# Layer 2 scatters its edge rows by relation with the row number of their aggregate; the dense stage gathers aggregates in that order and multiplies there

## The chip, the cores and the metric

One core of a Trainium2 chip runs the whole program in one launch. The metric is the device time of a launch in microseconds. The kernel is written in Bass: each engine has its own list of instructions, in the order in which the code gives them, and waits only where the code waits on a semaphore.

## The reference

Two graph networks on 100,000 nodes of 64 features and 25,000 edges (src, dst), sorted by dst, each edge with one of 32 relations. The second network has one 64 x 64 matrix per relation.

```
def sage_conv(x, src, dst, Wl, Wr, b):
    agg = segment_sum(x[src], dst); deg = segment_sum(1, dst)
    return agg / clip(deg, 1) @ Wl.T + x @ Wr.T + b
h0 = relu(batchnorm(sage_conv(x, ...Wl0, Wr0, b0)))          # 64 -> 128
h2 = relu(batchnorm(sage_conv(h0, ...Wl1, Wr1, b1))) + h0    # 128 -> 128
x1 = layernorm(x + sage_conv(h2, ...Wl2, Wr2, b2))           # 128 -> 64
rel_weight = einsum('rb,bio->rio', coeff, basis)             # 32 x 64 x 64
msg = x1[src] @ rel_weight[edge_type]
out = segment_sum(msg, dst) / max(in_degree, 1) + x1 @ self_weight + bias
return layernorm(x1 + out)
```

## The kernel before

There are 49 groups of 512 edges (4 tiles of 128), E_GROUPS, and 196 tiles of 512 nodes (195 and a short one), so each group of edges goes with four dense tiles. Sorted by relation and padded to whole tiles for each relation, the edges make 57 groups (R_GROUPS). Only nodes with incoming edges have an aggregate; its row lies in agg0, agg1 or agg2 at the place of the node's last edge, and slot_idx says for each edge the row of its source node's aggregate, or the zero row. The program is a sequence of stages, each with its own buffers and with a barrier at its end:

- order, layout: edge tables, weights, relation matrices to HBM.
- sums (lines 708 to 1195): GpSimd gathers x at src and at dst for each edge (indirect DMAs of 128 rows, L837 and L849). TensorE sums runs of equal dst (L277, L284), looks for the slots (L891), and forms the Gram matrix of all nodes from dense tiles xd (L902). The relation tables use the PSUM tile pRel in between (counts, places, relations).
- layer1 (L1200 on): for each dense tile two transposes (L1310), a copy with bias on VectorE (L1430), a store of the result to xT_dense, H0 = W0 x (L1317, L1318), ReLU on ScalarE, the next product (L1324) and its statistics on VectorE (L1435). Beside it, per group, the edge rows: gathers of agg0 (L1295), their own h0, and messages, summed to agg1.
- bn1 (L1464 on): the same products for rows at dst, for statistics; GpSimd does nothing there.
- layer2 (L1897 on): GpSimd gathers agg1 by slot_idx (L1979), TensorE makes messages and u = x + Wr2 h2 + b2 for the source rows (u_src) and the target rows (u_dst); agg2 is stored.
- dense (L2133 on): class DenseRows runs the 196 node tiles to their final output: second (L1728), first (L1720, L1721), third (L1738, L1742) on TensorE. Beside it, for each group of edges, GpSimd gathers agg2 (L2176), VectorE adds u_src and normalises to x1 (L2230 to L2249), and GpSimd scatters x1 to its place by relation, x1_by_rel (L2186).
- relations (L2272 on): for each of the 57 groups, load x1 rows, gather weights (L2315), transpose (L2326), copy (L2357), multiply (L2336), copy (L2369), store to msg_by_rel.
- final (L2377 on): gathers messages back in order of dst, sums them and overwrites the output rows of nodes with incoming edges.

The order around the change is set by the queues: each engine's code is a function group(g, slot, turn) called in a loop, and buffers of RING = 4 groups (or 2) with semaphores tie them. A DMA's queue is that of the engine that issues it: SyncE for plain loads and stores, ScalarE for some, GpSimd for all indirect ones.

## Time and profile before

| | |
|---|---|
| median of 3 runs | 3346.35 us (3343.78 to 3351.64) |
| profiled execution | 3362.46 us, span 3360.7 us |
| TensorE busy | 2871.0 us, 85% |
| VectorE, ScalarE, GpSimd busy | 2075.6, 1198.7, 1703.7 us |
| mean HBM traffic | 140 GB/s |

The rows shown further down have their columns in this way. In the table by stage, each row gives the stretch (us from the span's start), its length, and per engine the busy time with the count of instructions in brackets (PE TensorE, PEld its weight loads, DVE VectorE, ACT ScalarE, POOL GpSimd), then the granted clock of TensorE as a share of full speed (1.00 is 2.4 GHz, 0.50 is 1.2), the mean busy share of the 16 DMA engines, and GB/s. A row in order of time has its start, its duration, engine, line, operation, result<-operands, shape and how many equal ones stand together; brackets at its end hold the idle time ahead of it and what ended that. A float32 product appears as two passes, a transpose as one.

### The profile page before, as it was taken

What the parts mean: (1) busy time and instruction counts of PE and PEld (TensorE: products, weight loads), DVE (VectorE), ACT (ScalarE), POOL (GpSimd) and SP (SyncE); (2) the same over time, 40 slices, a digit from 0 to 9 for tenths busy, and PEclk for the clock granted to TensorE, in tenths of its full rate; (3) what the DMA queues carried; (4) which work ended last, traced back from release to release, by engine and by line L of the source; (5) the groups of instructions that cost most, each with busy time, mean ns of one, the idle gap of its engine ahead of it and who ended that gap; (6) DMA issues with size and microseconds to landing.
All of it is one profiled execution on the core that took longest, in us unless ns stands there. A gap on an engine that the chain in (4) does not pass through costs nothing. (4 is left out here: it accounts for less than half of the span.)

```text
span 3360.7 us, 62805 instructions
## 1 busy us (share of the span) xinstructions
PE 2871.0 (85%) x15525; PEld 2312.2 (69%) x15525; DVE 2075.6 (62%) x7078; ACT 1198.7 (36%) x4822; POOL 1703.7 (51%) x1743
## 2 busy tenths in 40 slices
PE   3889998799999989967889989999999766777676
PEld 1887898677777744436777767777777555666665
DVE  2547556466666633345565668888888613777776
ACT  0000000255555544421222258888888611000000
POOL 1777777333333200033444245555555475777776
PEclk9789888799999999988998989999999855555555
DMA  4566566588888756668999854444444243222222
GB/s 155 143 153 163 132 175 153 122 183 186 187 185 188 172 167 193 193 142 206 225 215 210 213 98 102 102 101 102 100 103 101 71 131 99 69 73 74 74 74 54
DMA packets 567673, 469.46 MB, mean 140 GB/s; under 512 B 241569, under 2 KB 461737, under 8 KB 566595
## 3 DMA queue, kind: packets, MB, share of 16 engines
q1 hardware_dynamic: 410193, 365.07, 35.9%
q0 software_dynamic: 53824, 60.41, 16.5%
q10 hardware_dynamic: 103536, 42.79, 5.1%
q14 instruction: 95, 0.78, 0.1%
q8 instruction: 25, 0.41, 0.1%
HBM read 299.14 MB, written 170.09 MB: 140 GB/s over the span
## 5 line engine op out<-in xcount | busy, mean ns | idle before, releaser
L1979 POOL DMA_INDIRECT layer_A<-agg,slot_idx x196 | 193.6, 988 | 551.4 <-POOLq L111 315.1
L1295 POOL DMA_INDIRECT layer_Z<-agg,layer_idx x196 | 187.3, 955 | 344.4 <-DMA layer_Z<-x_src 296.7
L277 PE MATMUL final_run_sums<-final_M,final_run_R 128*128 128x64 f32 x980 | 220.5, 422 | 147.4 <-DMA final_M<-msg_by_rel,final_idx 143.2
L2186 POOL DMA_INDIRECT x_by_rel<-dense_x,rel_pos x196 | 194.0, 990 | 272.2 <-DVE dense_x L2249 223.5
L277 PEld LDWEIGHTS final_run_sums<-final_M,final_run_R 128*128 128x128 f32 x980 | 212.8, 331 | 160.2 <-issue 157.0
L1435 DVE BATCH_NORM_STATS2 statD<-layer_pH 128x512 f32 (+1 forms) x196 | 136.6, 697 | 194.0 <-PE layer_pH L1324 194.0
L1742 PEld LDWEIGHTS dense_pU<-U_h,dense_dh 128*128 128x128 f32 x1568 | 237.3, 191 | 20.7
L2176 POOL DMA_INDIRECT dense_A<-agg,slot_idx x196 | 191.9, 979 | 101.5 <-issue 59.4
L837 POOL DMA_INDIRECT sums_xs<-in_x,sums_src_i x196 | 209.9, 1071 | 60.1 <-issue 59.8
L1738 PE MATMUL dense_pU<-U_x,dense_xT 128*128 128x256 f32 (+1 forms) x784 | 234.8, 381 | 5.2 <-DVE dense_dh L1829 5.2
L1742 PE MATMUL dense_pU<-U_h,dense_dh 128*128 128x128 f32 x1568 | 239.0, 275 | 0.0
L2434 POOL DMA_INDIRECT final_M<-msg_by_rel,final_idx x196 | 204.3, 1042 | 68.3 <-issue 45.7
L849 POOL DMA_INDIRECT sums_Z<-in_x,sums_dst_i x196 | 203.1, 1036 | 59.8 <-issue 59.8
L2443 POOL DMA_INDIRECT out<-final_o,final_idx x196 | 196.1, 1001 | 71.1 <-issue 59.1
L1728 PE MATMUL dense_dH<-dense_dh,dense_Wr1s 128*128 128x512 f32 x392 | 202.2, 598 | 14.6 <-ACT dense_dh L1773 14.6
L1324 PE MATMUL layer_pH<-layer_h0d,Wr1T 128*128 128x512 f32 x392 | 199.7, 591 | 0.5 <-DVE statD L1435 0.4
L873 ACT ACT_TABLE_LOAD x1 | 1.3, 1283 | 548.0 <-DVE sums_Z L297 548.0
L1779 ACT ACTIVATE dense_sq<-dense_pU 128x64 f32<-128x64 f32 (+1 forms) x784 | 164.3, 224 | 76.2 <-issue 63.8
L1779 ACT ACTIVATE dense_sq<-dense_y 128x64 f32<-128x64 f32 (+1 forms) x784 | 189.3, 252 | 0.0
L277 PE MATMUL sums_run_sums<-sums_xs,sums_run_R 128*128 128x65 f32 x980 | 136.1, 301 | 47.5 <-DMA sums_xs<-in_x,sums_src_i 44.6
L1839 DVE SCALAR_TENSOR_TENSOR dense_y<-dense_pU,dense_small,biasC_row 128x64 f32<-128x64 f32 (+1 forms) x784 | 168.4, 277 | 6.9
L277 PEld LDWEIGHTS sums_run_sums<-sums_xs,sums_run_R 128*128 128x128 f32 x980 | 132.0, 218 | 51.2 <-issue 38.8
(366 smaller groups left out, 7402.5 us busy)
## 6 DMA issues: line engine op xcount, KB each, us to landing
layer_run_dst_tile<-dst_flat SPq DMA_DIRECT2D x98, 256.0 KB
h_dst<-bn_h SPq DMA_DIRECT2D x98, 256.0 KB
sums_xd<-in_x SPq DMA_DIRECT2D x195, 128.0 KB
layer_xd<-in_x SPq DMA_DIRECT2D x195, 128.0 KB
xT_dense<-layer_xT SPq DMA_DIRECT2D x195, 128.0 KB
out<-dense_o SPq DMA_DIRECT2D x195, 128.0 KB
dense_xT<-xT_dense ACTq DMA_DIRECT2D x179, 128.0 KB
sums_run_dst_tile<-dst_flat SPq DMA_DIRECT2D x49, 256.0 KB
```

What stands on the lines that cost most here:

```text
L277: eng.matmul(self.place(slot, j), self.R[:, slot, self.FIRST[i] + j - i, :], message(i), start=j == 0 and i == 0, stop=False)
L837: eng.indirect_dma_start(xs[:, slot, j, 0:IN], None, x, bass.IndirectOffsetOnAxis(ap=src_i[:, t:t + 1], axis=0))\
L849: eng.indirect_dma_start(Z[:, slot, j, 0:IN], None, x, bass.IndirectOffsetOnAxis(ap=dst_i[:, t:t + 1], axis=0))\
L1324: eng.matmul(pH1[:, 0:w], Wr1T[:], h0d[:, slot % 2, 0:w], start=True, stop=True).then_inc(d_h1, 1)
L1728: eng.matmul(self.pH1[:, slot % 2, 0:w], self.Wr1s[:], self.h0[:, slot % 4, 0:w], start=True, stop=True)\
L1738: eng.matmul(bank[:, h * 256:(h + 1) * 256], self.xT[:, slot, h * p:(h + 1) * p], U_x[:], start=True, stop=False)
L1742: ins = eng.matmul(bank[:, q * P:(q + 1) * P], self.h2[:, slot % 2, (2 * k + h) * p:(2 * k + h + 1) * p], U_h[:], start=False, stop=k == 1)
L1779: ins = eng.activation(junk[0:p, slot % 2, q, :], rows[:, q, :], ACT.Square, accum_out=sums[0:p, slot % 4, q:q + 1])
L1979: eng.indirect_dma_start(A[:, slot, j, :], None, agg1, bass.IndirectOffsetOnAxis(ap=slot_idx[:, t:t + 1], axis=0))\
L2186: eng.indirect_dma_start(x1_by_rel, bass.IndirectOffsetOnAxis(ap=rel_pos[:, t:t + 1], axis=0), x1[:, slot, j, :], None).then_inc(scattered ...
L2434: eng.indirect_dma_start(M[:, slot, j, :], None, msg_by_rel, bass.IndirectOffsetOnAxis(ap=idx[:, slot, 0, j:j + 1], axis=0))\
L2443: eng.indirect_dma_start(out, bass.IndirectOffsetOnAxis(ap=idx[:, slot, 1, j:j + 1], axis=0), o[:, slot, j, :], None, bounds_check=N_NODES ...
```

## The change

In layer 2, the edge rows u are no longer stored in order of dst (u_src) for the dense stage. GpSimd scatters them by relation, u_by_rel, each with a 65th number, the row of its aggregate. The dense stage loads tiles of this table in relation order, gathers agg2 by the number in it, normalises, and multiplies by the relation's matrix; its result goes to msg_by_rel. The relation stage is gone. The weights (rel_W, 114 gathers) stay in SBUF and are gathered in bn1, as are agg1's rows for the first 24 groups of layer 2 (A_pre, 96 gathers). The dense stage thus has 57 groups of relation rows beside its 49 groups of node tiles. PSUM has eight banks: H0 and H1 of the dense stage have one each instead of two, to make room for pR. The transposes of x for dense tiles, their copy and the store of xT_dense go from layer 1 to sums, where xd is loaded anyway; the copy is ScalarE's, on a bank of pRel. Layer 1 loads xT_dense and has two H0 banks.

```
 sums, TensorE
                     for h in range(2):
                         rows = xd[0:p, slot % DRING, h, :]
-                        ins = eng.matmul(pGram[:, 0:P + 1], rows[:, 0:P], rows, start=False, stop=last and h == 1)
+                        eng.matmul(pGram[:, 0:P + 1], rows[:, 0:P], rows, start=False, stop=last and h == 1)
+                    eng.wait_ge(d_xT, d + 1)
+                    for h in range(2):
+                        ins = eng.transpose(pXT[:, h * p:(h + 1) * p], xd[0:p, slot % DRING, h, 0:P], ident[0:p, 0:p])
                     ins.then_inc(d_free, 1)
 sums, ScalarE
+                def copy_dense(g, j):
+                    d, w = g * J + j, 2 * rows_of(g * J + j)
+                    eng.wait_ge(d_free, DRING + d + 1)
+                    eng.wait_ge(xT_stored[j], 16 * g + 16)
+                    eng.activation(xT[:, j, 0:w], pXT[:, 0:w], ACT.Identity, bias=b2_pair[:]).then_inc(d_xT, 1)
+                    eng.wait_ge(d_xT, d + 2)
+                    eng.dma_start(at(xT_dense, d)[:, 0:w], xT[:, j, 0:w]).then_inc(xT_stored[j], 16)
 layer1, TensorE
                         if not isinstance(d, int) or d + 2 <= D_GROUPS:
-                            transpose_dense(d + 2, *later(slot * J + j, turn, 2, DRING))
-                        if not isinstance(d, int) or d + 1 <= D_GROUPS:
-                            first_dense(d + 1, slot * J + j + 1)
+                            first_dense(d + 2, *later(slot * J + j, turn, 2, DRING))
                         second_dense(d, slot * J + j)
 bn1, GpSimd
+                for n in range(R_TILES // 2):
+                    eng.indirect_dma_start(rel_W[:, n, :], None, weight_rows,
+                                           bass.IndirectOffsetOnAxis(ap=weight_row[:, n:n + 1], axis=0))\
+                        .then_inc(w_got, 16)
+                for t in range(PRE * J):
+                    eng.indirect_dma_start(A_pre[:, t, :], None, agg1,
+                                           bass.IndirectOffsetOnAxis(ap=slot_idx[:, t:t + 1], axis=0)).then_inc(a_got, 16)
 DenseRows
-                eng.wait_ge(self.h0_ready, d + 1)
-                bank = self.pH0[:, slot % 2]
+                eng.wait_ge(self.h0_ready, d + 2)
+                bank = self.pH0
...
                 eng.wait_ge(self.h0_ready, d + 3)
-                eng.wait_ge(self.h2_ready, d + 1)
-                eng.matmul(self.pH1[:, slot % 2, 0:w], self.Wr1s[:], self.h0[:, slot % 4, 0:w], start=True, stop=True)\
+                eng.wait_ge(self.h2_ready, d + 2)
+                eng.matmul(self.pH1[:, 0:w], self.Wr1s[:], self.h0[:, slot % 4, 0:w], start=True, stop=True)\
 layer2, GpSimd
+                def put_slots(h):
+                    slot = h % RING
+                    if h >= RING:
+                        eng.wait_ge(scattered[slot], 16 * J * (h // RING))
+                    eng.tensor_copy(ue[:, slot, :, OUT:].bitcast(I32), slot_idx[:, h * J:(h + 1) * J].unsqueeze(2))\
+                        .then_inc(s_slot, 1)
+                def scatter(h):
+                    slot = h % RING
+                    eng.wait_ge(s_slot, h + 1)
+                    eng.wait_ge(s_u, h + 1)
...
+                        eng.indirect_dma_start(u_by_rel, bass.IndirectOffsetOnAxis(ap=rel_pos[:, t:t + 1], axis=0),
+                                               ue[:, slot, j, :], None).then_inc(scattered[slot], 16)
+                for h in range(PRE, PRE + RING):
+                    gather(h)
...
                 for h in range(E_GROUPS):
-                    gather(h)
+                    if PRE < h and h + RING - 1 < E_GROUPS:
+                        gather(h + RING - 1)
+                    scatter(h)
+                    if h + 2 < E_GROUPS:
+                        put_slots(h + 2)
 dense, TensorE
+                def turn_rows(m, slot):
+                    eng.wait_ge(e_x1, m + 1)
+                    eng.wait_ge(c_M, m + 1)
+                    for h in range(2):
+                        ins = eng.transpose(pT[:, h * P:(h + 1) * P], x1[:, slot, 2 * h:2 * h + 2, :], ident[:])
+                    ins.then_inc(s_T, 1)
+                def products(m, slot):
+                    eng.wait_ge(c_T, m + 1)
+                    for h in range(2):
+                        for k in range(2):
+                            half = slice(k * IN, (k + 1) * IN)
+                            ins = eng.matmul(pR[:, k, h * OUT:(h + 1) * OUT], x1T[half, slot % 2, h * P:(h + 1) * P],
+                                             rel_W[half, 2 * m + h, :], start=True, stop=True)
+                    ins.then_inc(s_M, 1)
 dense, all engines
+            def groups(eng, group, finish):
+                for m in range(RING):
+                    group(m, m, 0)
+                loop_from(eng, RING, E_GROUPS - 5, RING, group)
+                for m in range(E_GROUPS - 5, E_GROUPS):
+                    group(m, m % RING, m // RING)
+                finish()
+                for m in range(E_GROUPS, R_GROUPS + 2):
+                    group(m, m % RING, m // RING)
```

What this does to the order on the engines, at three places. TensorE in layer 1 before, one tile: the run sums of the group (layer_run_sums), the transposes of a coming tile, its H0, and the product for the statistics.

```order
L202 MATMUL layer_run_sums<-layer_msg,layer_run_S 128x128
L206 MATMUL layer_run_sums<-layer_run_kept,layer_run_Q 128x128
L1308 REGISTER_ALU
L1310 MATMUL layer_pXT<-ident,layer_xd 128x128 x2
L1317 MATMUL layer_pH<-layer_xT,W_top 128x256
L1318 MATMUL layer_pH<-layer_xT,W_bot 128x256
L1324 MATMUL layer_pH<-layer_h0d,Wr1T 128x512
```

The same tile now:

```order
L202 MATMUL layer_run_sums<-layer_msg,layer_run_S 128x128
L205 REGISTER_ALU
L206 MATMUL layer_run_sums<-layer_run_kept,layer_run_Q 128x128
L1332 REGISTER_ALU
L1334 MATMUL layer_pH<-layer_xT,W_top 128x256
L1335 MATMUL layer_pH<-layer_xT,W_bot 128x256
L1341 MATMUL layer_pH<-layer_h0d,Wr1T 128x512
```

The two transposes are gone from between the run sums and H0; H0 is now that of the tile two ahead.

TensorE in dense now, one group of relation rows beside two of its four tiles (dense_pR holds the transposed rows and the messages, rel_W the weights); before, the rows with pR weren't there and the others stood in the same order.

```order
L1748 MATMUL dense_dH<-dense_dh,dense_Wr1s 128x512
L1740 MATMUL dense_dH<-dense_xT,W_top 128x256
L1741 MATMUL dense_dH<-dense_xT,W_bot 128x256
L1758 MATMUL dense_pU<-U_x,dense_xT 128x256
L1762 MATMUL dense_pU<-U_h,dense_dh 128x128 x2
L1758 MATMUL dense_pU<-U_x,dense_xT 128x256
L1762 MATMUL dense_pU<-U_h,dense_dh 128x128 x2
L2268 MATMUL dense_pR<-ident,dense_x 128x128 x2
L1748 MATMUL dense_dH<-dense_dh,dense_Wr1s 128x512
```

After the next tile stand the four products with rel_W. On VectorE the message copy (L2357) comes ahead of the edge rows at the start of a group:

```order
L1871 TENSOR_TENSOR dense_o<-dense_y,dense_small 128x256
L2357 COPY dense_msg<-dense_pR 128x2x2x64
L2330 TENSOR_TENSOR dense_A<-dense_ue,dense_A 128x256
L2333 BN_STATS dense_stats<-dense_A 128x6 x4
L2339 BN_AGGR dense_mv<-dense_stats 128x2 x4
L1849 SCALAR_TENSOR_TENSOR dense_dh<-dense_dH,dense_shift,dense_dh 128x512
```

Before, the same place read:

```order
L1851 TENSOR_TENSOR dense_o<-dense_y,dense_small 128x256
L2230 TENSOR_TENSOR dense_ue<-dense_ue,dense_A 128x256
L2233 BN_STATS dense_stats<-dense_ue 128x6 x4
L2239 BN_AGGR dense_mv<-dense_stats 128x2 x4
L1829 SCALAR_TENSOR_TENSOR dense_dh<-dense_dH,dense_shift,dense_dh 128x512
```

The residual (the last row) that frees the H1 bank thus has one instruction more ahead of it.

GpSimd in layer 2 now, around group 25, where gathers begin again between the scatters; before, this stage had only the gathers layer_A, 196 in a row.

```order
L2015 DMA u_by_rel<-layer_ue,rel_pos 29184x65 x4
L2005 COPY layer_ue<-slot_idx 128x4
L1996 DMA layer_A<-agg,slot_idx 128x128 x4
L2015 DMA u_by_rel<-layer_ue,rel_pos 29184x65 x4
L2005 COPY layer_ue<-slot_idx 128x4
```

The engine issues eight indirect DMAs a group there, and each scatter's wait stands ahead of the next group's gathers.

## Rows read from the trace of the kernel before

**Rows 1.** Busy time by stage: us, then each engine's busy us.

```profile
core 0: us, PE busy (x) PEld busy (x) DVE busy (x) ACT busy (x) POOL busy (x), PEclk, DMA share, GB/s
67.00:614.00 547.00, 477.44 (x3444) 453.92 (x3444) 317.42 (x955) 1.49 (x2) 414.23 (x398) 0.88 0.60 149
614.00:1188.00 574.00, 556.49 (x2842) 412.06 (x2842) 349.55 (x736) 292.75 (x490) 201.00 (x244) 0.98 0.79 179
1188.00:1474.00 286.00, 262.58 (x882) 131.26 (x882) 103.28 (x170) 126.98 (x197) 0.00 (x0) 0.97 0.60 180
1474.00:1946.00 472.00, 398.26 (x2548) 331.57 (x2548) 264.95 (x687) 101.67 (x147) 193.63 (x196) 0.89 0.87 204
1946.00:2670.00 724.00, 690.50 (x3534) 552.32 (x3534) 600.25 (x2507) 608.95 (x3773) 385.85 (x392) 0.98 0.46 98
2670.00:2821.00 151.00, 99.09 (x570) 70.97 (x570) 24.22 (x57) 21.89 (x57) 107.82 (x114) 0.50 0.45 124
```

**Rows 2.** The page's costliest groups: GpSimd gathers, busy and mean ns, idle.

```profile
L1979 POOL DMA_INDIRECT layer_A<-agg,slot_idx x196 | 193.6, 988 | 551.4 <-POOLq L111 315.1
...
L837 POOL DMA_INDIRECT sums_xs<-in_x,sums_src_i x196 | 209.9, 1071 | 60.1 <-issue 59.8
```

**Rows 3.** Order of time in sums, TensorE: start us, us, what.

```profile
302.69 1.95 PE L891 MATMUL sums_pTab<-sums_rise,sums_reached 98*128 98x129 f32 x16
310.29 1.95 PE L891 MATMUL sums_pTab<-sums_rise,sums_reached 98*128 98x129 f32 x16
```

**Rows 4.** Order of time in bn1, TensorE, two groups apart.

```profile
1441.60 0.60 PE L1520 MATMUL bn_pZ<-ident,bn_Z 128*128 128x128 f32 x4
1452.41 0.66 PE L1520 MATMUL bn_pZ<-ident,bn_Z 128*128 128x128 f32 x4
```

**Rows 5.** DMA queues in bn1, 1200 to 1440 us: packets, MB, share.

```profile
q1 hardware_dynamic: 65226, 45.71, 64.0%
```

**Rows 6.** Order of time at the end of layer 2, TensorE.

```profile
1916.40 2.42 PE L277 MATMUL layer_run_sums<-layer_msg,layer_run_R 128*128 128x64 f32 x20 [0.31 <-DVE layer_msg L2103]
1924.05 2.42 PE L277 MATMUL layer_run_sums<-layer_msg,layer_run_R 128*128 128x64 f32 x20 [0.27 <-DVE layer_msg L2103]
```

**Rows 7.** DMA queues, 1520 to 1900 us, then 2000 to 2640 us.

```profile
DMA packets 59887, 82.62 MB, mean 217 GB/s; under 512 B 8708, under 2 KB 35719, under 8 KB 59883
q0 software_dynamic: 5282, 10.80, 30.6%
...
q0 software_dynamic: 11464, 11.75, 19.0%
```

**Rows 8.** Order of time in dense, TensorE and VectorE, a group's start.

```profile
2290.34 1.02 PE L1728 MATMUL dense_dH<-dense_dh,dense_Wr1s 128*128 128x512 f32 x2
2291.81 0.41 DVE L2230 TENSOR_TENSOR dense_ue<-dense_ue,dense_A 128x256 f32<-128x256 f32 x1
2293.32 0.72 DVE L1829 SCALAR_TENSOR_TENSOR dense_dh<-dense_dH,dense_shift,dense_dh 128x512 f32<-128x512 f32 x1
2293.82 1.02 PE L1728 MATMUL dense_dH<-dense_dh,dense_Wr1s 128*128 128x512 f32 x2
```

**Rows 9.** Order of time in layer 1, one tile's transposes.

```profile
1167.82 0.38 PE L1310 MATMUL layer_pXT<-ident,layer_xd 128*128 128x128 f32 x2
1168.04 0.60 PE L1317 MATMUL layer_pH<-layer_xT,W_top 128*128 128x256 f32 x2
1168.24 0.48 DVE L1430 TENSOR_SCALAR layer_xT<-layer_pXT,b_pair 128x256 f32<-128x256 f32 x1
```

**Rows 10.** Order of time at dense's end and in relations.

```profile
2663.17 0.43 DVE L1851 TENSOR_TENSOR dense_o<-dense_y,dense_small 40x256 f32<-40x256 f32 x1
...
2811.40 1.12 PE L2336 MATMUL relations_pM<-relations_W,relations_xrT 64*128 64x64 f32 x8 [0.73 <-DMA relations_W<-rel_weights,relations_idx]
...
2818.18 0.42 DVE L2369 COPY relations_msg<-relations_pM 128x256 f32<-128x256 f32 x1 [2.74 <-PE relations_pM L2336]
```

**Rows 11.** The chain that ended last, a gather's landing.

```profile
2868.82 2.88 DMA final_M<-msg_by_rel,final_idx
```

More of the change, by code:

```diff
@@ L2035, in _ @@
                 third(0, 0)
-                loop(eng, LAST, RING, group)
+                for g in range(PRE):
+                    group(g, g % RING, g // RING)
+                loop_from(eng, PRE, LAST, RING, lambda g, slot, turn: group(g, slot, turn, False))
                 group(LAST, LAST % RING, LAST // RING)
@@ L2127, in _ @@
                 sum_e(0, 0, 0)
-                loop(eng, LAST, RING, group)
+                for g in range(RING):
+                    group(g, g, 0)
+                loop_from(eng, RING, LAST, RING, group)
                 group(LAST, LAST % RING, LAST // RING)
+        early.close()
         with ExitStack() as ctx:
@@ L2146, in _, with tiles, has @@
+            def tiles(m):
+                return range(PER) if not isinstance(m, int) or m < E_GROUPS else range(0)
+            def has(m):
+                return not isinstance(m, int) or 0 <= m < R_GROUPS
             @block.sync
             def _(eng):
[L2148 to L2156 removed]
@@ new lines, in group @@
+                def group(m, slot, turn):
+                    if tiles(m):
+                        dense.stores(eng, m, slot)
+                    if has(m + 3) and (not isinstance(m, int) or m > 0):
+                        eng.wait_ge(e_x1, m)
+                        load_e(m + 3, (slot + 3) % RING)
+                    if has(m - 2):
+                        eng.wait_ge(c_M, m)
+                        eng.dma_start(at(msg_tiles, m - 2), msg[:, slot % 2]).then_inc(m_stored[slot % 2], 16)
@@ L2197, in _ @@
+                for m in range(RING):
+                    gather(m, m, 0)
+                loop_from(eng, RING, R_GROUPS - 1, RING, gather)
+                m = R_GROUPS - 1
+                gather(m, m % RING, m // RING)
             @block.tensor
             def _(eng):
[L2199 to L2201 removed]
+                def turn_rows(m, slot):
[4 more added lines that the diff above has]
+                    ins.then_inc(s_T, 1)
@@ new lines, in products, with group @@
+                def products(m, slot):
+                    eng.wait_ge(c_T, m + 1)
+                    for h in range(2):
+                        for k in range(2):
[3 more added lines that the diff above has]
+                    ins.then_inc(s_M, 1)
+                def group(m, slot, turn):
+                    for j in tiles(m):
+                        dense.tensor(eng, PER * m + j, PER * slot + j)
+                        if j == 0 and has(m - 1):
+                            turn_rows(m - 1, (slot + 3) % RING)
+                        if j == 1 and has(m - 1):
+                            products(m - 1, slot + 3)
+                    if not tiles(m) and has(m - 1):
+                        turn_rows(m - 1, (slot + 3) % RING)
+                        products(m - 1, slot + 3)
@@ new lines, in root, with group @@
+                def root(m, slot):
+                    eng.wait_ge(e_var, m + 1)
+                    eng.activation(rstd[:, slot, 0, :], mv[:, slot, :, 1], ACT.Sqrt).then_inc(e_std, 1)
+                def group(m, slot, turn):
+                    for j in tiles(m):
+                        if j == 1 and has(m - 1):
+                            copy(m - 1, slot + 3)
+                        if j == 2 and has(m):
+                            root(m, slot)
+                        dense.scalar(eng, PER * m + j, PER * slot + j)
+                    if not tiles(m):
+                        if has(m - 1):
+                            copy(m - 1, slot + 3)
+                        if has(m):
+                            root(m, slot)
@@ L2375, in gnn_program @@
+                dense.start_vector(eng)
+                groups(eng, group, lambda: dense.finish_vector(eng))
         RING = 4
```

404 lines of the change are left out of this document (148 added, 256 removed).

## The prediction

> **What bounds the kernel now.** I read the page's slices first, then a table by stage, then in each stage the order of time of one group, and the DMA queues where a stage moves much data. The table [rows 1] shows five of the stages that the change touches and the relation stage; what follows them (final, the last 540 us of the span) is untouched. The reader is to see that no engine bounds the whole.
> - sums, 547 us: GpSimd issues 392 gathers at about 1.05 us, with 0.30 us between two [rows 2], which is 530 us. TensorE, once behind, passes a group of 512 edges in 7.6 us [rows 3], and waits for gathers otherwise: its granted clock is 0.88 of full, so between its levels.
> - layer 1, 574 us: TensorE is busy in 556 of them [rows 1]. It is the bound.
> - bn1, 286 us: TensorE again, but close to the transfers: two groups take 10.81 us [rows 4], 5.4 each. SyncE's queue alone holds 64% of the DMA engines [rows 5].
> - layer 2, 472 us: 9.4 us a group on average, though TensorE passes one in 7.65 us at the end, where no more loads run [rows 6]. In the middle the DMA engines move 217 GB/s [rows 7] at a share of 0.87 [rows 1]: DMA is the bound.
> - dense, 724 us: TensorE busy 690, VectorE 600, ScalarE 609 [rows 1]. One tile takes 3.48 us on TensorE [rows 8], a group of four 13.9.
> - relations, 151 us at half clock, 57 groups of a chain between engines.
>
> **The change part by part.** All in the profiled execution's own time: span 3360.7, run 3362.46 us.
>
> *Dense transposes from layer 1 to sums.* Layer 1 loses two transposes for each of 196 tiles. Their busy time is 0.38 us, but the next product starts 0.22 us after them [rows 9]: a pipelined engine gives back the spacing, not the busy time. 196 x 0.22 = -43 us. The price by busy time would be -75. VectorE's copy (0.48 us) and the stores leave too; both lay beside TensorE, so nothing more. Next late would be the path over statistics, 0.70 us for each tile against a new slot of 2.2 us: it fits.
> In sums TensorE gets 4 x 0.22 = 0.9 us a group, and one bank in which tile, copy and tile alternate. The copy is like the one of 0.48 us [rows 9]; a round of transposes, copy and signal is some 0.9 us against 0.65 us of products and transposes per tile, so a stall of 0.25 us, 1 us a group. 7.6 + 0.9 + 1.0 = 9.5 us, and some 0.8 for the work of the relation tables, beneath GpSimd's 10.8. GpSimd hides it, but the cover is now thin (0.5 us), and where the clock drops the engine falls behind for longer. I take +8 us, between -5 (busier TensorE, fuller clock) and +40 (0.8 us a group lost throughout).
>
> *Weights and 24 groups of aggregates gathered in bn1.* 114 + 96 = 210 gathers at 0.99 + 0.30 = 1.29 us [rows 2] are 271 us of GpSimd, beneath the 286 us of the stage, whose loop is 49 x 5.4 = 265 us, with statistics behind it. GpSimd is idle there today, so issue is hidden. The transfers aren't free. A gather of 256-byte rows took 0.34 us of all sixteen engines in the dense stage (19.0% of 640 us over 11.75 MB at 32.8 KB each), one of 512-byte rows 0.70 us in layer 2 (30.6% of 380 us over 10.80 MB at 65.5 KB) [rows 7]. That gives 114 x 0.34 + 96 x 0.70 = 106 us on top of 64% of 265, or 276 us of work in 265. By bytes it is milder: 51 + 10 MB at 217 GB/s are 281 us, +13. By shares at layer 2's 0.9 it is 307 us, +42. TensorE takes its loads with no spare time, so some of it must show: +22 us, from 0 (the idle third of the engines takes it all) to +60.
> The engines' 64% [rows 5] leave a third idle, and the rows alone don't say whether the loads wait. The Trainium skill (DMA: Bandwidth & Descriptors, SWDGE vs HWDGE vs iDMA) says that each DMA engine goes round its internal queues in turn, with the software queue beside the hardware ones. By that rule the loads lose turns although there is idle time, which leans to the upper half of this range; the idle share alone would give 0.
>
> *Layer 2.* It loses 96 gathers and the linear store of u_src (128 KB a group), and gains 196 scatters of 260-byte rows and 49 small copies on GpSimd. In the first 24 groups bytes fall from 1.9 to 1.6 MB a group; I take 8.6 us instead of 9.4, -19 us. From group 25 to 45, GpSimd has 4 gathers and 4 scatters, 8 x 1.29 = 10.3, and the small copy with its wait, estimated at 0.4 us: 10.7 us a group against 9.4 today. Behind each scatter's wait stands the next gather; TensorE waits for it only when the lead of three groups is used up. 21 x 1.3 = +27, less about 10 of lead. The sum is about 0, and +3 with the first sixteen gathers ahead of scatter 0. Ends: -30 (TensorE at 7.65 in the first half) and +50 (scatters at 0.70 instead of 0.34: 196 x 0.36 = 70 us of transfers, most of it in a DMA-bound stage).
> The scatter of 256-byte rows shares the 0.34 us above with the gathers. The Trainium skill (DMA: Bandwidth & Descriptors, Specifications) says that a transfer under 512 B makes the engine read, modify and write. By that rule the new scatter costs more than the plain store that it replaces, and +50 would be nearer than 0.
>
> *Dense stage.* It loses nothing on TensorE. Each group gains two transposes (0.22 us) and eight passes of weight products, 1.12 us at half clock [rows 10], so 0.56 at full: +0.8. The banks for H0 and H1 shrink from two to one. For H0 nothing changes: its wait is the one that the product ahead of it already has. For H1 the product of tile d+1 now waits until VectorE has read tile d. At the group's start VectorE first does the edge rows: from 2291.81 to the end of its residual at 2294.04, while TensorE started its next slot at 2293.82 [rows 8]. With the new message copy of 0.42 us [rows 10] ahead, that residual ends at about 2294.5 against a slot start at 2294.04: a stall of 0.5 us, once a group. +1.3 us x 49 = +64 us, between +39 (no stall) and +110 (VectorE late for a second tile of each group). ScalarE's extra copy of 0.4 us fits, as 609 of 724 is 11.7 a group. GpSimd falls from eight DMAs a group to four or five, with no scatter to wait for.
> Then a tail: 57 - 49 = 8 groups of relations without dense tiles. The last loads go out only after the last dense store has landed, about 5 us; then five sets of four gathers at 5.1 us, the last landing of 2.9 us [rows 11], and two estimates: rows to x1 4 us (the part shown in [rows 8] is 1.5 of it), product, copy and store 5 us: 43 us with the stage's close.
>
> *Relation stage gone.* Dense now ends on VectorE at 2663.6 [rows 10], 718 us after its start. New: 718 + 64 + 43 = 825, against 724 + 151 = 875: -50 us.
>
> **Sum:** +8 - 43 + 22 + 3 - 50 = -60 us: 3302 us in the profile's own time. The median of the runs is 16 us under the profiled run, so 3287 us.
>
> **Rivals.**
> A. *Transfers collide (slower).* Place: bn1 and layer 2, where GpSimd's gathers and short scatters share the engines with SyncE's loads. For it: double buffers without slack, a share of 0.87 in layer 2. Against: a third idle in bn1. Price at the upper ends: bn1 +60, layer 2 +50, against +22 and +3: 85 us more, 3372. It decides slower from 60 us of added transfer time on, that is, 1.2 us for each of the 49 groups in the two stages together.
> B. *VectorE becomes the dense bound.* With one H1 bank each late residual stops TensorE. For it: VectorE idles mainly behind ScalarE; 12.2 us busy a group plus the copy. Against: after the first tile it has over 1 us to spare. +110 instead of +64: 3333.
> C. *All is hidden better.* Layer 1 returns its busy time, -75; bn1 hides its gathers, 0; layer 2 -20; sums 0: -145 with the same dense. 3201.
> D. *The relation work is not absorbed,* the tail and group cost return all of 151 us: -50 becomes 0, 3337.
>
> **Chances.** Forecast with its neighbourhood (3250 to 3320) 0.58; B 0.08 and D 0.08; A 0.12; C 0.14. A difference under 0.2% (7 us) is about what a measurement can't tell from none. Faster takes the forecast, C, and 0.14 of B and D: 0.86; same 0.04, half from D and half from a mild A; slower 0.10, the rest of A. Range 3225 to 3345: it leaves the half of C, and A.
>
> **What would show it.** Layer 1 near 531 us with TensorE's slot at 2.2 us; 3.48-us tiles in dense with one longer per group, about 15.2 us a group; a tail of eight groups of 5 us with GpSimd in step; bn1 some 20 us longer with waits of pZ for bn_A; in layer 2 two paces, under 9 and over 10 us. Wrong would be: sums over 570 us (TensorE becomes the bound there), a bn1 unchanged or over 330, or a dense group of 16 us and more.

## The result and the profile after

The changed kernel takes 3450.3 us (median of 4 runs, 3445.7 to 3453.4) against 3346.3 us before: 1.031 of it, with an interval of 1.029 to 1.0325. It is slower by 104 us, where the forecast was 59 us faster, and it lies outside the range (3225 to 3345). The profiled execution has a span of 3448.9 us, 88 more than before; the other 16 us are those by which the profiled run of the kernel before (3362.5) lay over its median. The kernel before was timed anew beside each group of experiments, with medians from 3336 to 3351 us on different chips. Each ratio below is to the median beside it; a difference in us between two experiments can be off by some 10 us, and the stage times show better what an edit did.

The table by stage, with the stages cut as in [rows 1] (dense in two pieces: with its own tiles, then the eight groups behind them), columns as there:

```profile
67.00:633.00 566.00, 497.12 (x3836) 448.01 (x3836) 319.33 (x955) 94.07 (x198) 396.60 (x397) 0.98 0.72 189
633.00:1165.00 532.00, 513.99 (x2450) 365.77 (x2450) 268.18 (x540) 286.71 (x490) 198.52 (x245) 0.98 0.70 145
1165.00:1566.00 401.00, 273.01 (x882) 138.10 (x882) 102.60 (x165) 127.72 (x197) 198.15 (x210) 0.86 0.75 153
1566.00:2036.00 470.00, 399.63 (x2548) 330.56 (x2548) 265.83 (x693) 101.62 (x147) 318.88 (x345) 0.88 0.73 192
2036.00:2863.00 827.00, 771.26 (x4014) 607.28 (x4014) 618.24 (x2556) 630.81 (x3821) 196.30 (x207) 0.96 0.40 87
2863.00:2912.00 49.00, 15.99 (x90) 10.96 (x90) 24.90 (x130) 5.10 (x17) 19.95 (x21) 0.50 0.62 58
```

Against [rows 1]:

| stage | before | after | change | predicted |
|---|---|---|---|---|
| sums | 547 | 566 | +19 | +8 (-5 to +40) |
| layer 1 | 574 | 532 | -42 | -43 |
| bn1 | 286 | 401 | **+115** | +22 (0 to +60) |
| layer 2 | 472 | 470 | -2 | +3 (-30 to +50) |
| dense, with relations | 875 | 876 | **+1** | -50 |

Three of five terms lie within their ranges or near them. Two do not: bn1 misses by 93 us, dense by 51.

**bn1.** TensorE does the work of [rows 1] (273 us busy in place of 263), but in 401 us. Four stretches of 20 us show when it goes wrong; the rel_W gathers end at 1311 us, and the agg1 gathers follow:

```profile
1280.00:1300.00 20.00, 18.58 (x67) 9.67 (x66) 5.68 (x9) 9.83 (x16) 15.12 (x17) 1.00 0.70 203
1320.00:1340.00 20.00, 10.93 (x37) 5.46 (x38) 3.79 (x6) 5.28 (x8) 15.12 (x17) 0.93 1.00 151
1360.00:1380.00 20.00, 3.92 (x8) 1.29 (x6) 1.89 (x3) 1.55 (x2) 15.12 (x17) 0.67 1.01 91
1400.00:1420.00 20.00, 0.00 (x0) 0.00 (x0) 0.00 (x0) 0.00 (x0) 15.12 (x17) 0.50 0.93 75
```

The last two columns are what to read together. The DMA engines go from 0.70 busy to fully busy, and what they move falls from 203 to 75 GB/s. That isn't too many bytes; something makes each byte dear. The queues say which. q0 is the queue of GpSimd's indirect DMAs, q1 that of SyncE's loads and stores; from 1320 to 1440 us the agg1 gathers are all that is new:

```profile
DMA packets 10969, 11.13 MB, mean 93 GB/s; under 512 B 7530, under 2 KB 7530, under 8 KB 10969
q0 software_dynamic: 2531, 5.19, 81.7%
q1 hardware_dynamic: 8438, 5.94, 15.7%
```

A gather of 128 rows is 65.5 KB, so 5.19 MB are 79 gathers, and 81.7% of 120 us over 79 is 1.24 us of all sixteen engines each. The prediction used 0.70 [rows 7]. SyncE's own loads and stores, 64% of the engines in [rows 5], are down to 15.7%, and TensorE waits for the loads, once for 18 us in a row:

```profile
1382.14 1.11 PE L1540 MATMUL bn_pZ<-ident,bn_Z 128*128 128x128 f32 x4 [18.22 <-DMA bn_A<-agg]
```

**Dense.** An ordinary group takes about what was predicted. TensorE's second product of four tiles, one group apart (line 1748, in order of time):

```profile
2283.88 1.12 PE L1748 MATMUL dense_dH<-dense_dh,dense_Wr1s 128*128 128x512 f32 x2
2287.46 1.02 PE L1748 MATMUL dense_dH<-dense_dh,dense_Wr1s 128*128 128x512 f32 x2
2290.94 1.02 PE L1748 MATMUL dense_dH<-dense_dh,dense_Wr1s 128*128 128x512 f32 x2
2295.06 1.10 PE L1748 MATMUL dense_dH<-dense_dh,dense_Wr1s 128*128 128x512 f32 x2 [0.26 <-DVE dense_dh L1849]
2299.30 1.13 PE L1748 MATMUL dense_dH<-dense_dh,dense_Wr1s 128*128 128x512 f32 x2
```

From 2283.88 to 2299.30 are 15.4 us (predicted 15.2), and the wait for the single H1 bank is there, 0.26 us once a group in place of 0.5. The work takes the rest: four slots of 13.9 us before [rows 8] are 15.4 now, 1.24 us more without the wait, in place of 0.8. The two errors partly cancel, so it is in part luck that the group comes out. The loss is elsewhere, once in four groups, where ScalarE's loop turns back:

```profile
2306.36 1.02 PE L1748 MATMUL dense_dH<-dense_dh,dense_Wr1s 128*128 128x512 f32 x2
2312.76 0.22 ACT L1799 ACTIVATE dense_sq<-dense_pU 128x64 f32<-128x64 f32 x1 [5.71 <-issue]
2314.41 2.08 PE L1748 MATMUL dense_dH<-dense_dh,dense_Wr1s 128*128 128x512 f32 x2 [4.19 <-ACT dense_dh L1793]
2321.50 1.13 PE L1748 MATMUL dense_dH<-dense_dh,dense_Wr1s 128*128 128x512 f32 x2
```

ScalarE stands still for 5.7 us and waits for nothing that the profile shows ("issue"). TensorE stands 4.2 us for it, and afterwards runs at 1.2 GHz for a few microseconds (granted clock 0.50 from 2314 to 2318 us): the product takes 2.08 us instead of 1.02, the next slot 7.1 instead of 4.2. Together 6.8 us a turn. In the kernel before the same place reads:

```profile
2307.76 0.23 ACT L1779 ACTIVATE dense_sq<-dense_pU 128x64 f32<-128x64 f32 x1 [2.81 <-issue]
2309.41 1.12 PE L1728 MATMUL dense_dH<-dense_dh,dense_Wr1s 128*128 128x512 f32 x2 [1.52 <-ACT dense_dh L1773]
```

A halt of 2.8 us, of which TensorE's slack leaves 1.5, and no drop of the clock (1.00 from 2309 to 2312 us). The loop turns back nine times, and nine times some 5 us more are 45 us. The halt was in the trace of before, and the prediction had not looked at it.

### The profile page after: what moved, and what is told of

Read it like the earlier page. It is cut to its first block and busy times, and to the rows that moved or that the text cites. A ratio compares the mean times of both kernels' runs of the same rounds, so it can differ in the third digit from the quotient of the medians.

```text
span 3448.9 us, 61966 instructions
## 1 busy us (share of the span) xinstructions
PE 2857.7 (83%) x15525; PEld 2260.8 (66%) x15525; DVE 2013.9 (58%) x7002; ACT 1290.9 (37%) x5026; POOL 1726.9 (50%) x1824
## 3 DMA queue, kind: packets, MB, share of 16 engines
q0 software_dynamic: 54848, 61.56, 17.8%
## 5 line engine op out<-in xcount | busy, mean ns | idle before, releaser
L2253 POOL DMA_INDIRECT dense_A<-agg,dense_ue x228 | 216.2, 948 | 651.4 <-DMA dense_ue<-u_by_rel 595.4
L870 ACT ACTIVATE sums_xT<-sums_pRel,b_pair 128x256 f32<-128x256 f32 x196 | 92.6, 472 | 470.7 <-PE sums_pRel L930 464.7
L2015 POOL DMA_INDIRECT u_by_rel<-layer_ue,rel_pos x196 | 204.8, 1045 | 111.4 <-issue 109.5
L1748 PE MATMUL dense_dH<-dense_dh,dense_Wr1s 128*128 128x512 f32 x392 | 217.9, 639 | 46.0 <-ACT dense_dh L1793 36.1
L841 POOL DMA_INDIRECT sums_xs<-in_x,sums_src_i x196 | 198.8, 1014 | 60.1 <-issue 59.5
L1607 DVE COPY bn_h<-bn_pH 128x512 f32<-128x512 f32 x49 | 33.9, 692 | 300.5 <-PE bn_pH L1559 210.6
L1793 ACT ACTIVATE dense_dh<-dense_dH,dense_shift,bn 128x512 f32<-128x512 f32 x196 | 152.3, 777 | 117.2 <-PE dense_dH L1741 114.1
L1996 POOL DMA_INDIRECT layer_A<-agg,slot_idx x100 | 103.2, 1032 | 163.9 <-POOLq L111 136.8
```

The costliest lines, as they stand in the source:

```text
L841: eng.indirect_dma_start(xs[:, slot, j, 0:IN], None, x, bass.IndirectOffsetOnAxis(ap=src_i[:, t:t + 1], axis=0))\
L1748: eng.matmul(self.pH1[:, 0:w], self.Wr1s[:], self.h0[:, slot % 4, 0:w], start=True, stop=True)\
L2015: eng.indirect_dma_start(u_by_rel, bass.IndirectOffsetOnAxis(ap=rel_pos[:, t:t + 1], axis=0), ue[:, slot, j, :], None).then_inc(scattered[ ...
L2253: eng.indirect_dma_start(A[:, slot, j, :], None, agg2, bass.IndirectOffsetOnAxis(ap=ue[:, slot, j, OUT:].bitcast(I32), axis=0))\
```

## Experiments: the dear gathers of bn1

Most slots of slot_idx belong to nodes without an incoming edge (an estimate: with 25,000 edges that end on 100,000 nodes at random, a chance of e^-0.25 = 78%), and all of these point to one and the same zero row. Theory H: reads of that one row stand in line. Theory Q: what costs is the software queue beside SyncE's.

**e1_spread_zero**: the changed kernel with 128 zero rows (the edit in outline; the zeros are written to all of them).

```
- agg1 = scratch("agg1", [E_ROWS + 1, HID])        # agg0, agg2 alike
+ agg1 = scratch("agg1", [E_ROWS + P, HID])
- slot_idx = slot_base + ZERO_ROW                  # 0 for a node without an edge
+ slot_idx = slot_base + ZERO_ROW + partition      # and slot_base less by it where there is one
```

> The changed kernel, but a node without an edge reads one of 128 zero rows (its partition's own) and no longer the one shared zero row; the output is the same. In the changed kernel bn1 lasts 401 us instead of 286. From 1320 to 1450 us the DMA engines are at 0.9 to 1.0 and move 60 to 150 GB/s, while the agg1 gathers run: 0.63 us of one engine for each 2-KB packet at the end, where the rel_W gathers just before, in the same stage, take 0.064 us for each 1-KB packet. Theory H (one hot row): most of the indices name one and the same 512 bytes of memory, and the reads of it queue up. Then bn1 falls to about 300 us, layer 2 gains too (its agg1 gathers cost 0.37 us a packet): 3300 to 3345 us. Theory Q (queue turns): what costs is that 96 gathers of 512-byte rows stand beside SyncE's loads, whatever they read. Then nothing changes: 3440 to 3455 us.

Measured: 3312.2 us, 0.991 of before (0.988 to 0.995); 138 us less than the changed kernel. bn1 is 296 us, 10 more than before, where the forecast had 22. The queues in the same place (1320 to 1430 us):

```profile
DMA packets 31062, 25.65 MB, mean 233 GB/s; under 512 B 22384, under 2 KB 22384, under 8 KB 31062
q1 hardware_dynamic: 28246, 19.88, 61.0%
q0 software_dynamic: 2816, 5.77, 20.0%
```

The same gathers, of the same size, from the same queue, now cost 0.25 us (20.0% of 110 us over 88) instead of 1.24, and SyncE's queue has its 61% again. Over the whole page the software queue falls from 17.8% of the span to 8.6%, with 54,848 packets and 61.56 MB in both. H holds, and Q, which had expected no change, falls.

**e4_before_spread**: the kernel before with the same edit.

> The kernel before with 128 zero rows instead of one, nothing else. Theory H (one hot row): layer 2's agg1 gathers now take a third of the engines (5.9 MB in 200 us at 33.2%); by the price of rel_W's rows it would be a tenth. Layer 2 is bound by DMA in its middle (share 0.9 and more), so it falls from 472 us towards 49 x 7.65 = 375: 3260 to 3310 us. The dense stage's agg2 gathers get cheaper as well, which costs nothing there. Theory Q: no change, 3346 us.

Measured: 3269.0 us, 0.979 (0.976 to 0.982). Layer 2 falls from 472 to 394 us; its gathers take 0.22 us (10.9% of 310 us over 157) instead of 0.70. So the price of 0.70 in [rows 7], which the prediction took for the price of a 512-byte row, was already mostly a line in front of one row.

**e2_pre4**: `PRE = 24` becomes `PRE = 4`.

> The changed kernel with PRE = 4: 16 gathers of agg1 rows in bn1 instead of 96, the other 80 again in layer 2. It measures what the 80 gathers cost in bn1 and what they cost in layer 2. Both theories (one hot row; queue turns) expect bn1 near 300 us (100 less), rel_W's 114 gathers staying there at little cost. In layer 2 GpSimd then has 4 gathers and 4 scatters for nearly every group, 10.7 us each: 45 x 10.7 = 480 and ends, about 510 us against 470. In sum 3390 us, range 3370 to 3430. If bn1 stays above 340 us, the rel_W gathers or the queue itself cost, and not agg1.

Measured: 3417.7 us, 1.023 (1.020 to 1.027). bn1 is 300 us: the 114 rel_W gathers with 16 agg1 gathers cost 14 us there, the other 80 agg1 gathers 101 us. Layer 2 is 539 us, 30 more than expected: the gathers are dear there as well.

**e3_interleaved**: the 210 gathers of bn1 issued in turn.

```
- for n in range(114): gather rel_W[n]
- for t in range(96):  gather A_pre[t]
+ for k in range(114): gather rel_W[k]; if k < 96: gather A_pre[k]
```

> The changed kernel with bn1's 210 gathers issued alternately (one rel_W, one agg1), so that an agg1 gather goes out every 2.6 us instead of every 1.2 us, and over the whole stage. Theory Q (queue turns, a backlog of gathers that go out faster than they are served): the loads keep their turns, 64% + 0.34/2.6 + 0.70/2.6 = 104% of the engines: bn1 about 310 us, 3360 us in all. Theory H (one hot row): every agg1 gather still costs its engines what it did. If that is a fixed cost of 1.2 us for each of 96 (0.63 x 32 / 16), 115 us of all engines wherever they stand, against a free third of 401 us: bn1 340 to 400 us, 3390 to 3450. If the price of a packet grows with how many of the gathers are under way at once, H also expects near 3360; then the first run tells the two apart.

Measured: 3353.9 us, 1.005 (1.003 to 1.007), bn1 308 us. Order alone gives back 93 of 115 us. That can't be a fixed price: over 1170 to 1440 us q0 has 18.8% of the engines, and less 0.13 us for each rel_W gather (10.5% of 100 us over 81 in the changed kernel, 1200 to 1300 us) that leaves 0.38 us for an agg1 gather. Q had named the same time, so the decision between H and Q rests on e1.

**h1_four_under_way**: the changed kernel, with gather t of agg1 waiting until gather t - 4 has landed (four semaphores in turn).

> The changed kernel (one zero row) with at most four of bn1's agg1 gathers under way at a time. So far a gather of 128 agg1 rows took, of all sixteen engines, 1.20 us in bn1 where one goes out every 1.25 us without a limit, 0.75 us in layer 2 before (four at a time), about 0.38 us where one went out every 2.6 us, and 0.25 us with 128 zero rows. Theory K (the queue for the one row grows with how many reads of it are under way): with four the price is near layer 2's 0.75, the 96 gathers take 1.3 to 1.6 us each on GpSimd, and bn1 is 310 to 345 us instead of 401: 3360 to 3395 us. Theory F (a fixed 1.2 us wherever they stand beside SyncE's loads): bn1 stays at 390 or over, 3440 us.

Measured: 3377.9 us, 1.011 (1.007 to 1.014), bn1 330 us. Time and bn1 are where theory K had them, and a fixed price (bn1 at 390 or over) is out. But the price is 0.93 us (51.4% of 159 us over 87), and a gather goes out every 1.77 us: dearer and later than K had it. So the price falls when fewer reads are under way, but layer 2, with four under way as well, had 0.70: their number isn't all that sets it, and what else does was not tested.

**h2_eight_zero_rows**: as e1, but `partition & 7`.

> The changed kernel with eight zero rows instead of one (partition number modulo 8); with 128 it took 3312 us. If the cost is reads of one row standing in line, an eighth of the readers per row nearly ends it: 0.25 to 0.35 us a gather, bn1 296 to 310, 3312 to 3330 us. If what counts is that all these rows lie close together in memory (eight rows are 4 KB, 128 are 64 KB), much of the cost stays: bn1 over 340, 3360 us or more.

Measured: 3310.6 us, 0.991 (0.987 to 0.994), bn1 296 us: eight rows do what 128 do, with 0.26 us a gather (20.7% of 110 us over 88). It is the single row, and not a region of 4 KB.

## Experiments: ScalarE's halt in dense

**f1_pe_written_out**: the kernel before, TensorE's dense groups written out (`for g in range(E_GROUPS)` in place of the loop), as in the changed kernel.

> The kernel before, with TensorE's 49 dense groups written out instead of looped (as in the changed kernel), nothing else. In the changed kernel ScalarE stands still for 5.2 to 5.7 us at each turn of its dense loop (every fourth group), in the kernel before for 2.8 us; TensorE waits 4.2 against 1.5 us for it. Theory C (code): ScalarE's jump back needs its instructions anew, and TensorE's straight code, fetched at the same time, makes that slower. Then the halts here go to 5 us and dense gains some 4 us for each of 11 turns: +35 to +55 us, 3380 to 3400. Rival B (banks): the halt is the same but a single H0 and H1 bank no longer hides it, or something else of the new stage makes it longer; then this kernel stays at 3346 (3340 to 3352) with halts of 2.8 us.

Measured: 3348.7 us, 0.999 (0.996 to 1.0015), halts of 2.9 to 3.2 us. Theory C falls here: TensorE's straight code by itself does not lengthen the halt to 5 us.

**f2_one_bank**: the kernel before with one H0 and one H1 bank.

```
- self.pH0 = psum("dH0", 2) ... self.pH1 = psum("dH1", 2)
+ self.pH0 = psum("dH0")    ... self.pH1 = psum("dH1")
- wait h0_ready >= d + 1; wait h2_ready >= d + 1
+ wait h0_ready >= d + 2; wait h2_ready >= d + 2
```

> The kernel before, with one bank each for H0 and H1 in the dense stage instead of two, nothing else. The prediction gave the single banks 0.5 us a group, for a late residual: +25 us. In the trace of the changed kernel the wait in an ordinary group is 0.26 us, once, and the larger wait is at ScalarE's loop turn. Theory C (code): 0 to +15 us, halts of 2.8 us as before: 3346 to 3361. Rival B (banks): TensorE loses what it ran ahead with at each turn: +30 to +60 us, 3376 to 3406.

Measured: 3367.3 us, 1.0067 (1.0045 to 1.0088): +22 us, near the 25 that the prediction gave the stall, and between the two theories' ranges. The halts stay at 2.8 to 2.9 us. The bank isn't the cause either.

**f3_act_written_out**: e1 with ScalarE's dense groups written out, so that nothing turns back.

> The changed kernel with 128 zero rows (3312 us) and with ScalarE's dense groups written out instead of looped, so that it has no loop turn. Both theories on dense: the halts of 5 us go, and with them about 4 us of TensorE at each of 11 turns and the drop of its clock behind them: dense from 857 to about 800 us, 3262 us in all (3255 to 3280). If straight code on two engines is fetched too slowly, ScalarE would instead stand still here and there throughout, and the time stays at 3300 or over.

Measured: 3277.2 us, 0.978 (0.974 to 0.982), 35 less than e1. No halt over 1 us that ends in "issue" is left, and dense with its tail is 818 us instead of 857, so nine turns cost 39 us in e1 (the expectations count 11 or 12 turns).

**f4_before_spread_xT**: e4 with the transposes moved to the first stage.

> The kernel before with 128 zero rows (3269 us) and one part of the change alone: the dense tiles' transposes in the first stage instead of layer 1. The prediction gave this part +8 us in the first stage (and at most +40) and -43 us in layer 1; in the traces of before and after it is +20 and -42. Measured alone it should be -12 to -23 us: 3246 to 3257 us. If its cost in the first stage were due to other parts of the change, it would be near -35: 3234.

Measured: 3275.5 us, 0.978 (0.975 to 0.982), where e4 had 3269.0 (0.979): outside the expected 3246 to 3257. By stages the part does what was expected: sums +29, layer 1 -42, -13 in all. But dense and relations, whose code it doesn't touch, take 890 us instead of 868, and at each turn ScalarE now halts twice, 2.8 and 1.2 to 1.5 us. That gave theory P, placement. What the part does change is how much code ScalarE has ahead of its dense loop. Counted in the built programs: the loop has 395 instructions before and 399 after, and starts at number 612 before, 795 in f4 and 799 in the changed kernel. Within blocks of 256, which the theory takes to be the unit of loading, that is 100, 27 and 31.

**g1_placed_back** and **g2_placed_away**: nothing but empty semaphore increments on ScalarE at the end of layer 2, 69 in e1 and 183 in e4.

```
+ for _ in range(69): eng.sem_inc(s_pad, 1)
```

> The changed kernel with 128 zero rows (3312 us, ScalarE's halts in dense 4.8 to 5.3 us), with 69 empty semaphore increments on ScalarE at the end of layer 2, nothing else. The increments move the start of ScalarE's dense loop in its code from instruction 799 to 868, that is from 31 to 100 within a block of 256, where it is in the kernel before (612, which is 100 in its block; halts 2.8 us). Theory P (placement): the halt at a jump back depends on where the loop lies in the blocks in which code is loaded. Then the halts are 2.8 us again, TensorE waits 1.5 instead of 4.2 us for them, and dense falls from 857 to 820 to 835 us: 3275 to 3290 us. Rival L (load): the halt is long because the new stage's other engines load code too; then the halts stay at 5 us and the time at 3312.

> The kernel before with 128 zero rows (3269 us, halts 2.8 us, dense and relations 868 us), with 183 empty semaphore increments on ScalarE at the end of layer 2, nothing else. They move the start of the dense loop to instruction 795, where it is in the kernel with the xT part moved (27 in its block), whose dense and relation stages took 890 us, with a second halt of 1.5 us right behind the first. Theory P (placement): here too the second halt appears, dense and relations 885 to 895 us, 3285 to 3300 us in all (up to 8 us of it may be the increments themselves, at layer 2's end). Theory L (load): no second halt, 3269 to 3277 us.

Measured: 3278.6 us for g1 (e1: 3312.2) and 3294.0 for g2 (e4: 3269.0). 69 instructions that do nothing win 34 us, 183 lose 25. By stages, dense with what follows falls from 857 to 824 us in g1; in g2 it rises from 868 to 892, and layer 2, which has the increments at its end, from 394 to 401. The dense stage of g1 at a turn:

```profile
2240.48 0.22 ACT L1803 ACTIVATE dense_sq<-dense_pU 128x64 f32<-128x64 f32 x1 [2.81 <-issue]
2242.13 1.12 PE L1752 MATMUL dense_dH<-dense_dh,dense_Wr1s 128*128 128x512 f32 x2 [1.30 <-ACT dense_dh L1797]
```

and that of g2:

```profile
2295.25 0.22 ACT L1783 ACTIVATE dense_sq<-dense_pU 128x64 f32<-128x64 f32 x1 [2.83 <-issue]
2296.76 0.20 ACT L1783 ACTIVATION_READ_ACCUMULATOR dense_sq<-dense_pU 128x1 f32 x1 [1.28 <-issue]
2298.29 1.13 PE L1732 MATMUL dense_dH<-dense_dh,dense_Wr1s 128*128 128x512 f32 x2 [2.92 <-ACT dense_dh L1777]
```

Theory P holds in both directions. In g1 the halt is back to the 2.8 us of before, and in g2 the second halt appears. The page of the changed kernel lists the code's own transfers, 8.2 KB each on one queue and 16.4 KB on the other:

```profile
q8 instruction: 64, 1.05, 0.1%
q14 instruction: 105, 0.86, 0.1%
```

The traces tie them to the halts. In the nine microseconds around a halt's end (8 before it, 1 after), q14 has two packets in the kernel before, e4, f1, f2, g1 and h3, whose loops start at 100 in a block; three in f4 and g2 (27); and four in the changed kernel, e1 and h1 (31). That holds at each of the 69 halts over 2.5 us that these traces show. Over the whole of dense q14 has 73 packets in the changed kernel and 42 in f3, where nothing turns back. So the halt goes with the number of code transfers at the turn: 2.8 to 3.2 us with two, 2.8 to 3.0 and then 1.2 to 1.5 with three, 4.7 to 6.0 with four. Why the change of four places from 27 to 31 brings a fourth was not tested; those kernels differ in the loop's length and in TensorE's code too.

The Trainium skill (Runtime: NRT & Kernel Launch, Instruction fetch mechanics) says that code is fetched ahead in sequence only, in blocks of 256 instructions, and that a taken branch whose target is outside the blocks held has to wait for a fetch. The trace agrees so far as it goes: the halt stands at the turn of a loop of 395 or 399 instructions and nowhere in the written-out form. The size of a block is not measured here; two starts 256 apart, 612 and 868, had the same halt.

**h3_paced_and_placed**: the changed kernel, one zero row as it was, with the order of e3 and the 69 increments.

> The changed kernel with its one zero row, with both causes found taken away by order alone: bn1's gathers issued alternately (3354 us by itself) and ScalarE's dense loop moved by 69 empty increments to the place in its block of code that it has in the kernel before (-34 us in the kernel with 128 zero rows). If the two causes are separate and are what the prediction missed, the gains add up: 3320 us (3312 to 3328), faster than before by 0.4 to 0.8%. If they share something, the sum stays above 3335.

Measured: 3309.1 us, 0.9915 (0.989 to 0.9945), span 3307.3. The two causes add up, and a little more (3312 to 3328 expected): bn1 is 309 us, dense with its tail 827, near the 825 on record. The forecast in full is not reached by it. That was 3287 of 3346 us, 0.982 of before; h3 is at 0.9915. In the profile's own time it comes nearer (3307 for 3302), since the profiled run of before, from which the sum started, was a long one.

## The better version

**g3_all_early** and **g4_before_best**. g3 keeps the idea of the change and drops what made it dear; g4 is the best that I have without the idea.

```
g3: 128 zero rows; ScalarE's dense groups written out
- PRE = 24
+ PRE = E_GROUPS            # all agg1 gathers in bn1, none in layer 2
- rel_W gathered in bn1     # 114 gathers, 29 KB a partition
+ W[:, slot] gathered in dense, two a group
+ TensorE's groups in layer 2 and GpSimd's gathers in dense written out as well
g4: f4 with ScalarE's dense groups written out
```

> The idea of the change with its costs taken out: 128 zero rows; all 196 agg1 gathers in bn1 (no gather in layer 2, where GpSimd only scatters); the relation weights gathered in the dense stage, two a group, in place of 114 gathers in bn1; ScalarE's dense groups written out. By the theories so far: bn1 about 300 us (196 x 1.29 = 253 us of GpSimd beneath it), layer 2 from 458 to 385 to 400 (196 scatters at 1.29 = 253 us, TensorE's 7.65 us a group decides), dense and what follows 818 as in the kernel with ScalarE written out: 3277 - 65 = 3212 us (3195 to 3235). If the gathers of bn1 still cost turns of its loads, bn1 goes to 330 and the sum to 3240.

> The kernel before with 128 zero rows, the xT part of the change (transposes in the first stage) and ScalarE's dense groups written out: the comparison for the kernel above, with relation stage, x1 scatters in dense and agg1 gathers in layer 2 as before. By theory P the 890 us of dense and relations fall to 845 (no loop turn: 868 less 12 x 1.75, and no second halt): 3275 - 45 = 3230 us (3215 to 3245).

Measured on one chip: g3 3219.9 us (3219.1 to 3224.1), 0.9646 of before (0.961 to 0.968); g4 3231.2 us (3230.4 to 3236.0), 0.9686 (0.965 to 0.972). g3's bn1, layer 2 and dense with its tail:

```profile
1165.00:1464.00 299.00, 265.45 (x882) 131.53 (x882) 103.29 (x170) 128.09 (x197) 184.21 (x196) 0.97 0.74 215
1464.00:1863.00 399.00, 372.95 (x2552) 311.32 (x2552) 265.38 (x690) 101.68 (x147) 225.94 (x245) 0.96 0.69 211
1863.00:2686.00 823.00, 762.10 (x4101) 600.91 (x4100) 643.26 (x2682) 632.75 (x3838) 324.19 (x342) 0.96 0.34 95
```

Twice as many agg1 gathers as in the changed kernel fit into bn1 at 299 us, and layer 2 is at 399. Folding the relation stage, in g3's form with all its gathers early, is then worth 11 us of the 116 that g3 gains over before; the other 105 are the zero rows, the moved transposes and the loop turn.

## Why the prediction was wrong, step by step

- *Dense transposes.* Layer 1 was right: it gave 42 us (43 from the spacing of 0.22 us; the busy time would have said 75). Sums gave +19 for +8, within its range, but the cover did not hold. TensorE waits 32 us in all for ScalarE's copy, 131 times some 0.25 us, which is the stall that was named, and its group in a plain stretch takes 9.9 us for the 9.5 forecast. Once behind it hardly catches up: its wait for gathers falls from 45 us to 7.5, and GpSimd in turn waits 24 us, 18 of them in a row, for the store of its rows (agg<-sums_Z), for which it did not wait before. f4, with this part alone, has +29 in sums.
- *Gathers in bn1: the failed step.* The term was +22 (0 to +60), measured +115. The mechanism named was transfers that collide. What was wrong is the price of a gather: 0.70 us from layer 2 was taken as a property of 512-byte rows, and moved to a place where gathers go out every 1.25 us instead of four a group. The price measured in bn1 grows with the reads of the one zero row under way: 0.25 us without it, 0.38 spread out, 0.93 with four under way, 1.24 in a row. At 1.24 us the 96 gathers need 119 us of all engines by themselves. At e1's price the term measures +10. The upper bound of +60 was worked out from the same 0.70 and so bounded nothing. (By bytes the prediction has 281 less 265 as 13; it is 16, which changes nothing.) The rule of turns between queues, which the prediction weighed, leaned to the right side, but SyncE's queue kept 61% of the engines beside the same gathers once the rows were spread, so it isn't what cost.
- *Layer 2.* Right in sum (-2 for +3), and two paces are there: 8.2 us a group to group 24 (8.6 forecast), 9.9 from 25 to 45 (10.7; over 10 had been named as the sign). But the first half is TensorE at 7.6 us with one gap of 19 us at its start, the case that the prediction had kept for its lower end, and not 8.6 us of transfers. The stated fear, 0.70 us for each scatter under 512 bytes, did not come: in e1, q0 takes 9.0% of layer 2's 460 us for 196 scatters and 100 gathers, 41 us; less 100 x 0.22 (e4's price) that is an estimate of 0.10 us a scatter. What the change costs here shows only once the gathers are cheap: 460 us in e1 against 394 in e4, as GpSimd must issue eight a group in the second half.
- *Dense stage: the second failed step.* The group came out (15.4 us for 15.2), with the stall too high and the work too low. Missing was the turn of ScalarE's loop: the prediction carried over 1.5 us a turn unseen, inside the 718 us, and it became 6.8 us. It also read ScalarE as less busy than it was: 609 us over 49 groups are 12.4 us a group, not 11.7. With the loop placed back (g1) dense takes 775 us and its tail 49, together 824; predicted were 782 and 43, 825.
- *From the profile's time to the median.* The forecast took off 16 us, because the profiled run of before lay that far over its median. The changed kernel's profiled run (3450.8) lies at its median, so these 16 us belong to the miss too.
- *Rival A* named bn1 and the sign, but gave 3372 at its upper ends and 12% of the chance, and its mechanism was too many transfers for the engines, where bn1 moved few bytes at a high price; in layer 2, its other place, nothing was lost. *B, C and D* did not happen.

## What to carry to other kernels

A price read from a trace holds for the conditions in which it was read: before moving an indirect transfer, look at what its indices point to, and if many of them name one row, give that row a few copies (eight were enough in the changed kernel; 128 alone made the kernel before 2.1% faster). Busy DMA engines with falling GB/s were the sign of it here. And before trusting a stage's sum, look in each engine's rows for idle time ended by "issue" at loop turns: here 183 instructions that do nothing, ahead of the loop, lengthened it; moving the loop by 69 shortened it; and writing it out took it away.

## What was unexpected in the hardware

- A gather of 128 rows of 512 bytes, most of them one and the same row, took from 0.38 us (one every 2.6 us) to 1.24 us (one every 1.25 us) of all sixteen DMA engines; with eight or 128 copies of that row 0.22 to 0.26.
- The turn of a loop of nearly 400 instructions halted ScalarE for some 2.8 us, for some 4.2 in two pieces, or for 4.7 to 6.0, with two, three or four code transfers at the turn. Empty instructions ahead of the loop alone moved it from the last to the first (e1 to g1) and from the first to the second (e4 to g2).
- A halt of TensorE of 1.5 us left its granted clock as it was; one of 4.2 us was followed by products at half speed (2.08 for 1.02 us) for some microseconds. In e1 halts of 3.2 to 3.8 us did either: after 3.42 us the product took 2.08 us, after 3.81 us 1.12.
- A scatter of 128 rows of 260 bytes took, by the estimate above, 0.10 us of all engines.
